# Quantised cross-attention: the transposes of each query tile in two DMAs of 24 blocks instead of four of 12

## The chip, the cores and the metric

The kernel is one program on one core of a Trainium2 chip. The metric is the device time of one execution in microseconds (us). The kernel before takes 3723.18 us (median of 3 runs, 3721.86 to 3725.31). One more execution was taken with the hardware profiler.

## The reference, cut to what matters

Two layers of gated cross-attention and mixture-of-experts follow one another. The change lies in the cross-attention of the second layer: 16 heads of 16 dimensions, 800 queries (8 x 100) and all 11552 context rows (8 x 1444) as keys. Queries, keys and values are rounded to 8 bits, and so are the softmax's weights:

```python
q = _fq_sym(q, axis=-1)
k = _fq_sym(k, axis=-1)
v = _fq_sym(v, axis=2)
attn = jnp.einsum('bhqd,bhkd->bhqk', q, k)
attn = jax.nn.softmax(attn.astype(jnp.float32), axis=-1)
attn = _fq_unsigned(attn, axis=-1)      # q = clip(round(x / s), 0, 255) * s
out = jnp.einsum('bhqk,bhkd->bhqd', attn, v)
```

## The kernel before

`attention1` computes it in 100 tiles (`NTILE`). A tile is 128 queries of one head against all keys; 96 of them (`NMAIN`, 16 heads x `QT1` = 6) are main tiles, and the last four (`NLEFT`) hold the 32 remaining queries of four heads each. The keys are cut into `NR` = 4 key ranges of `RK` = 2888 keys, and each range into two units of 1536 and 1352 keys, so a tile has `NU` = 8 units. The loops are unrolled for each engine, and semaphores alone set the order between engines. For tile t and key range g the stages are:

1. TensorE, `scores` (L1641): three score matmuls for each unit (L1625; in the last four tiles L1636, 12 smaller ones). It waits until VectorE has read the unit before last, since there are two sets of three PSUM banks.
2. VectorE, `evacuate` (L1569): scales a unit into `sc` and takes its maximum, 8 instructions for a tile. `sc` holds six key ranges, so each second unit waits for an exponential (`exp_done`). `largest(t-1)` comes after unit 0 of tile t, and `bias(t-1)` (L1542) after unit 1: only then is the bias of tile t-1 known.
3. ScalarE, `exps` (L1512): the exponential of a key range, written as bytes to `pi[:, g]`. Its first one waits for `bias(t)`; each waits until the transpose of the previous tile's same range has landed (`pt_in[g]`), since `pi` has one buffer for each range.
4. SyncE, `turn` (L1440): a DMA transpose of `pi[:, g]` (as 16-bit pairs, 12 blocks of 128x128) to `pp[:, g]`, once the exponential is done and GpSimd has read the previous content.
5. GpSimd (L1498): converts `pp[:, g]` to bf16 in `pt[:, g]`, once the transpose has landed and TensorE has used the previous content.
6. TensorE, `weigh` (L1663): 12 value matmuls for each unit out of `pt[:, g]`. They run `VLAG` = 18 units behind the scores: with the scores of unit u of tile t+2 comes, right after them in the same queue, the value piece of unit u-2 of tile t. The piece of an even unit waits for the conversion of its range (`conv_done`).

SyncE's queue holds, besides the turns, the loads of the next head (`head`: keys L1417, queries L1419, values L1420; 15 times among the main tiles, after the turns of the second tile of a head) and, around the last four tiles, the loads of their keys (`left_keys`, L1426) and values (`left_values`, L1432), one of each behind one turn. All are taken in program order.

Of the kernel before, what the change touches and what calls it, by code (L numbers as in the profile page):

```python
# [18 lines left out]
I16 = mybir.dt.int16  # L19
# [57 lines left out]
def wait_apart(eng, sem, value, passed):  # L77


    eng.wait_ge(sem, value)  # L80
    eng.sem_inc(passed, 1)


def token_tiles(ap):

    full = ap[0:(NT - 1) * P, :].rearrange("(n p) d -> p n d", p=P)
    return full, ap[(NT - 1) * P:T, :]
# [887 lines left out]
NR = 4  # L975
# [379 lines left out]
def attention1(nc, ident, q_dram, nsq_dram, nsql_dram, k_dram, v_dram, sv_dram, Wp, bp, out):  # L1355
# [8 lines left out]
    with ExitStack() as ctx:  # L1364
        sp = Space(nc, ctx, "a1")
# [11 lines left out]
        pi = sp.sb("pi", [P, NR, NB * 2 * P], U8)  # L1377
        pp = sp.sb("pp", [P, NR, NB, P], I16)
# [18 lines left out]
        N_WEIGHTS, N_HEAD = 8 + NR, 16 * (2 + NR)  # L1397
        kv_in = (kv_in0, kv_in1)
        kl_in = [sp.sem(f"kl_in{g}") for g in range(NR)]
        pt_in = [sp.sem(f"pt_in{g}") for g in range(NR)]  # L1400
        block = ctx.enter_context(nc.Block())

        EXP0, CONV0, EVAC0, DONE0 = NPAIR, 2 * NR, 2, 2
# [2 lines left out]
        @block.sync  # L1406
        def _(sync):
            sync.dma_start(nsq[:, 0:NMAIN], nsq_dram).then_inc(w_in, 16)
            for i in range(4):
                sync.dma_start(nsq[32 * i:32 * i + 32, NMAIN:NTILE],  # L1410
                               nsql_dram.rearrange("t (l i) -> i t l", i=4)[i],
                               allow_slow_non_contiguous=True).then_inc(w_in, 16)
            sync.dma_start(svc[:, :], sv_dram.rearrange("(c p) a -> p (c a)", p=P),
                           allow_slow_non_contiguous=True).then_inc(w_in, 16)

            def head(h, par):
                sync.dma_start(kb[:, par, :], k_dram[h]).then_inc(kv_in[par], 16)  # L1417
                for g in range(NR):
                    sync.dma_start(qb[rng(g), par, g, :], q_dram[h]).then_inc(kv_in[par], 16)  # L1419
                sync.dma_start(vb[:, par].rearrange("p c d -> p (c d)"),  # L1420
                               v_dram[h].rearrange("p c d -> p (c d)")).then_inc(kv_in[par], 16)

            def left_keys(lt, g):
                if lt:
                    sync.wait_ge(a_done, DONE0 + NU * (NMAIN + lt - 1) + 2 * g + 2)
                sync.dma_start(kl[rng(g), :, :], k_dram[4 * lt:4 * lt + 4, rng(g), :].rearrange("h p n -> p h n")  # L1426
                               ).then_inc(kl_in[g], 16)

            def left_values(lt, g):
                if lt:  # L1430
                    sync.wait_ge(pv_done, 2 * NR + NR * (NMAIN + lt - 1) + g + 1)
                sync.dma_start(vl[:, :, g * CH:(g + 1) * CH, :].rearrange("p h c d -> p h (c d)"),  # L1432
                               v_dram[4 * lt:4 * lt + 4, :, g * CH:(g + 1) * CH, :].rearrange("h p c d -> p h (c d)")
                               ).then_inc(vl_in, 16)

            def turn(tile, g):

                wait_apart(sync, exp_done, EXP0 + NR * tile + g + 1, passed)
                wait_apart(sync, conv_done, CONV0 + NR * tile + g - NR + 1, passed)
                sync.dma_start_transpose(pp[:, g], pi[:, g, :].bitcast(I16)).then_inc(pt_in[g], 16)  # L1440

            def pair(hp, last):
                for par in range(2):
                    for qt in range(QT1):
                        tile = hp * (2 * QT1) + par * QT1 + qt
                        for g in range(NR):
                            turn(tile, g)
                            if last and par == 1 and qt == QT1 - 1:
                                left_keys(1, g)
                        if qt == 1 and not (last and par == 1):  # L1450

                            wait_apart(sync, pv_done, NR * tile + NR, passed)
                            head(2 * hp + par + 1, 1 - par)

            sync.wait_ge(set_up, 1)
            sync.wait_ge(q_cleared, 1)
            head(0, 0)
            for g in range(NR):
                sync.dma_start(ql[rng(g)], q_dram[:, :, QT1 * P:T].rearrange("h p t -> p h t")).then_inc(w_in, 16)
            sync.dma_start(wp[:, :, :], Wp.rearrange("(c p) n -> p c n", p=P)).then_inc(w_in, 16)  # L1460
            sync.dma_start(bpb[:, :], bp.to_broadcast([P, D])).then_inc(w_in, 16)
            for g in range(NR):
                left_keys(0, g)
                left_values(0, g)
            for hp in range(0, H1 // 2 - 1):
                pair(hp, False)
            pair(H1 // 2 - 1, True)
            for lt in range(NLEFT):
                for g in range(NR):
                    turn(NMAIN + lt, g)  # L1470
                    if lt + 2 < NLEFT:
                        left_keys(lt + 2, g)
                    if 1 <= lt:
                        left_values(lt, g)
            full, rest = token_tiles(out)
            sync.wait_ge(res_done, NT)
            sync.dma_start(full, res[:, 0:NT - 1, :]).then_inc(stored, 16)
            sync.dma_start(rest, res[0:TR, NT - 1, :]).then_inc(stored, 16)
            sync.wait_ge(stored, 32)

        @block.gpsimd
        def _(pool):

            pool.memset(qb[:, :, :, :], 0.0).then_inc(q_cleared, 1)
            pool.memset(vb[:, 1], 0.0).then_inc(pool_own, 1)
            pool.memset(pt[:, :, :, :, :], 0.0).then_inc(pool_own, 1)
            pool.memset(pi[:, :, RK:], 0).then_inc(pool_own, 1)
            pool.wait_ge(pool_own, 3)
            pool.nop().then_inc(set_up, 1)
            pool.nop().then_inc(conv_done, CONV0)  # L1490

            for i in range(0, NTILE // 2):
                for j in range(2):
                    tile = 2 * i + j
                    for g in range(NR):
                        wait_apart(pool, pt_in[g], 16 * (tile + 1), passed)
                        wait_apart(pool, pv_done, NR * tile + NR + g + 1, passed)
                        pool.tensor_scalar(pt[:, g], pp[:, g].bitcast(U8).rearrange("p b (q s) -> p b s q", s=2),  # L1498
                                           1.0, 0.0, ALU.mult, ALU.add).then_inc(conv_done, 1)

        @block.scalar
        def _(act):
            act.wait_ge(set_up, 1)
            act.nop().then_inc(exp_done, EXP0)

            def exps(tile, t, slot, k, first=False):
                act.wait_ge(bias_done, tile + 1)
                act.wait_ge(o_evac, EVAC0 + slot[1])
                for g in range(NR):
                    if not first:  # L1510
                        wait_apart(act, pt_in[g], 16 * tile, passed)
                    act.activation(pi[:, g, 0:RK], sc[:, (NR * t + g) % NPAIR, :], ACT.Exp,  # L1512
                                   bias=nb[:, t % 2:t % 2 + 1], scale=1.0,
                                   accum_out=sums[:, slot[0], k, g:g + 1]).then_inc(exp_done, 1)

            for t in range(2 * QT1):
                exps(t, t, (t // QT1, 0), t % QT1, first=(t == 0))
            for hp in range(1, H1 // 2):
                for t in range(2 * QT1):
                    exps(hp * (2 * QT1) + t, t, (t // QT1, 2 * hp + t // QT1 - 1), t % QT1)  # L1520
            for lt in range(NLEFT):
                exps(NMAIN + lt, NMAIN + lt, (2, 0), lt)
# [263 lines left out]
```

## Time and profile before

| | |
|---|---|
| median of the runs | 3723.18 us |
| profiled execution, whole | 3723.98 us |
| its span, first to last instruction | 3722.3 us |
| attention1, first evacuation to last | about 2118 to 3450 us |
| busy share of the span: TensorE / VectorE / ScalarE / GpSimd | 77 / 62 / 50 / 38 % |
| VectorE's evacuations (L1569) | 800, 1283.1 us |
| exponentials (L1512) | 400, 1076.1 us |
| conversions (L1498) | 400, 1092.6 us |
| DMA transposes (L1440) | 400, 3.7 us from issue to landing in the median |

The busy shares are means over the whole program, whose first 2000 us are other stages. In a timeline each row gives start, length, engine, line, operation, operands, how many instructions are merged, and in brackets the idle time of the engine before it and what ended that. PE is TensorE's matmuls, PEld its weight loads, DVE VectorE, ACT ScalarE, POOL GpSimd, SPq SyncE's queue.

### The profile page before, as it was taken

Reading aid. Unit: us, or ns where it says so; the run is one execution under the profiler, and the core shown is the slowest. Engines: PE = TensorE matmul, PEld = TensorE weight load, DVE = VectorE, ACT = ScalarE, POOL = GpSimd, SP = SyncE. Lnnn points to the kernel's source line nnn. Section 1 sums busy time; section 2 is a strip of 40 time slices with the busy share of each in tenths; the row PEclk is TensorE's granted clock in tenths of the full one; section 3 lists DMA queues with packets and bytes.
Section 4 is the critical chain, followed back from the end, with each engine's and each line's share of the span. In section 5 each row is a group of like instructions: output and inputs, shape, how many; then the busy total and the mean of one; then the engine's idle time right before and its main releaser. Section 6 shows DMA issues by size and latency. Waiting matters only on the chain. (4 is left out here: it accounts for less than half of the span.)

```text
span 3722.3 us, 58189 instructions
## 1 busy us (share of the span) xinstructions
PE 2881.2 (77%) x22280; PEld 1849.7 (50%) x22280; DVE 2317.8 (62%) x3745; ACT 1858.2 (50%) x2966; POOL 1398.1 (38%) x955
## 2 busy tenths in 40 slices
PE   6999999999999996867761476767666666666497
PEld 3657575756565665656650144444444444442354
DVE  3333343343433343228887499999999999995332
ACT  3444444354444442003330188888888888885110
POOL 1010101010101010005541288888888888885100
PEclk9999999999999997879985599999999999995698
DMA  3000000000000002322322478777777777779301
GB/s 103 18 19 1 19 1 19 1 19 2 18 2 18 2 1 73 128 84 64 91 54 87 87 136 154 137 140 139 139 150 139 140 139 145 144 125 200 86 30 53
DMA packets 716175, 289.12 MB, mean 78 GB/s; under 512 B 639906, under 2 KB 696770, under 8 KB 715542
## 3 DMA queue, kind: packets, MB, share of 16 engines
q1 hardware_dynamic: 715898, 285.40, 36.4%
q8 instruction: 177, 2.90, 0.3%
q14 instruction: 100, 0.82, 0.1%
HBM read 101.67 MB, written 25.55 MB: 34 GB/s over the span
## 5 line engine op out<-in xcount | busy, mean ns | idle before, releaser
L1569 DVE CUSTOM_DVE_ANT_0 a_sc<-a_banks,a_sq 128x1536 f32<-128x1536 f32 (+1 forms) x800 | 1283.1, 1655 | 51.3 <-PE a_banks L1636 36.4
L1512 ACT ACTIVATE a_pi<-a_sc,a_nb 128x2888 uint8<-128x2888 f32 x400 | 1076.1, 2691 | 273.6 <-DVE a_nb L1542 271.0
L1498 POOL TENSOR_SCALAR a_pt<-a_pp 128x3072 bf16<-128x3072 uint8 x400 | 1092.6, 2752 | 278.8 <-DMA a_pp<-a_pi 262.2
L1625 PE MATMUL a_banks<-a_kb,a_qb 128*128 128x512 f16 (+1 forms) x2304 | 614.1, 376 | 366.3 <-DVE a_mx L1569 365.7
L311 POOL TENSOR_SCALAR a_krow<-a_krow,a_kstat 128x128 f32<-128x128 f32 (+1 forms) x384 | 135.4, 372 | 1192.1 <-DVE a_kstat L475 1192.1
L1663 PEld LDWEIGHTS a_banks<-a_vb,a_pt 128*128 128x128 bf16 x9408 | 372.4, 96 | 219.4 <-DMA a_bpb<-in_bp 33.9
L1625 PEld LDWEIGHTS a_banks<-a_kb,a_qb 128*128 128x128 f16 x2304 | 164.4, 98 | 544.6 <-DVE a_mx L1569 438.2
L421 PE MATMUL a_banks<-a_V,a_PT 128*100 128x128 f32 (+1 forms) x3072 | 423.3, 278 | 7.2 <-DVE a_PT L525 3.8
L1663 PE MATMUL a_banks<-a_vb,a_pt 128*128 128x16 bf16 x9408 | 387.0, 170 | 42.9 <-DMA a_bpb<-in_bp 33.8
L421 PEld LDWEIGHTS a_banks<-a_V,a_PT 128*100 128x100 f32 (+1 forms) x3072 | 364.6, 168 | 73.3 <-issue 44.6
L365 PE MATMUL a_banks<-a_KT,a_QO 128*100 128x512 f32 (+1 forms) x768 | 376.6, 577 | 4.5 <-ACT a_KT L574 4.5
L530 DVE TENSOR_SCALAR a_orow<-a_banks,a_soft 100x128 f32<-100x128 f32 x128 | 44.9, 351 | 466.2 <-PE a_banks L421 466.2
L580 ACT ACTIVATE a_prob<-a_prob,a_soft 100x1444 f32<-100x1444 f32 x128 | 191.9, 1499 | 147.0 <-DVE a_soft L516 147.0
L410 PEld LDWEIGHTS a_banks<-all_ident,a_prob 100*128 100x128 f32 (+1 forms) x1536 | 156.6, 139 | 177.5 <-issue 68.8
L513 DVE CUSTOM_DVE_ANT_0 a_prob<-a_banks,a_mask 100x1444 f32<-100x1444 f32 x128 | 212.7, 1661 | 43.3 <-PE a_banks L365 42.9
L410 PE MATMUL a_banks<-all_ident,a_prob 100*128 100x100 f32 (+1 forms) x1536 | 200.8, 257 | 24.4 <-issue 24.4
L590 ACT COPY a_PT<-a_banks 128x400 f32<-128x400 f32 x128 | 63.0, 492 | 311.2 <-PE a_banks L410 311.2
L555 ACT ACTIVATE a_junk<-a_krow 128x128 f32<-128x128 f32 (+1 forms) x384 | 114.1, 298 | 154.1 <-DVE a_krow L481 154.1
L339 PE MATMUL a_banks<-a_wk,a_ctx 128*128 128x512 f32 (+1 forms) x384 | 183.5, 600 | 3.1 <-DMA a_ctx<-in_ctxT 3.1
L339 PE MATMUL a_banks<-a_wv,a_ctx 128*128 128x512 f32 (+1 forms) x384 | 181.6, 595 | 0.0
L481 DVE TENSOR_TENSOR a_krow<-a_banks,a_bk 128x512 f32<-128x512 f32 x96 | 66.3, 691 | 120.4 <-PE a_banks L339 120.4
L1144 PE MATMUL kv_kp<-kv_w,kv_ctx 128*128 128x256 f32 (+1 forms) x384 | 116.0, 430 | 24.6 <-DVE kv_kb L1209 10.5
(217 smaller groups left out, 3251.4 us busy)
## 6 DMA issues: line engine op xcount, KB each, us to landing
a_ctx<-in_ctxT SPq DMA_DIRECT2D x8, 1444.0 KB, 6.1
a_kb<-k_split SPq DMA_DIRECT2D x16, 722.0 KB, 4.5
a_kl<-k_split SPq DMA_DIRECT2D x16, 722.0 KB, 9.4
kv_ctx<-in_ctxT SPq DMA_DIRECT2D x20, 512.0 KB, 4.5
k_split<-kv_kT SPq DMA_DIRECT2D x80, 128.0 KB, 2.3
m_wi<-in_wi SPq DMA_DIRECT2D x8, 1024.0 KB, 7.8
m_wo<-in_wo SPq DMA_DIRECT2D x8, 1024.0 KB, 10.0
a_pp<-a_pi SPq DMA_TRANSPOSE x400, 3.7
```

The lines of the kernel that those rows point to most:

```text
L311: i = pool.tensor_scalar(krow[0:n, c, g * HD:(g + 1) * HD], krow[0:n, c, g * HD:(g + 1) * HD], kstat[0:n, 3, c * NKV + g:c * NKV + g + 1], ...
L339: mm = pe.matmul(SB[j][c % 3][0:n, :], cx[:, k, c * P:c * P + n], w[:, k, :], start=(k == 0), stop=(k == DC - 1))
L365: mm = pe.matmul(SB[h % 2][n][0:S, 0:w], QO[:, h, :], KT[:, h // G, at:at + w], start=True, stop=True)
L410: mm = pe.transpose(to[0:n, j * S:(j + 1) * S], prob[:, h % 2, c * P:c * P + n], ident[0:S, 0:S])
L421: mm = pe.matmul(BO[0:S, 0:HD], PT[0:n, g, j * S:(j + 1) * S], V[0:n, c, (h // G) * HD:(h // G + 1) * HD], start=(c == 0), stop=(c == KC - 1))
L513: dve.tensor_tensor_reduce(prob[:, h % 2, :], score_of[h % 2], maskt[:, :], 1.0, -HUGE, ALU.add, ALU.max, soft[:, 0, h:h + 1]).then_inc(ma ...
L580: act.activation(prob[:, h % 2, :], prob[:, h % 2, :], ACT.Exp, bias=soft[:, 1, h:h + 1], accum_out=soft[:, 2, h:h + 1]).then_inc(exp_done, 1)
L1498: pool.tensor_scalar(pt[:, g], pp[:, g].bitcast(U8).rearrange("p b (q s) -> p b s q", s=2), 1.0, 0.0, ALU.mult, ALU.add).then_inc(conv_don ...
L1512: act.activation(pi[:, g, 0:RK], sc[:, (NR * t + g) % NPAIR, :], ACT.Exp, bias=nb[:, t % 2:t % 2 + 1], scale=1.0, accum_out=sums[:, slot[0 ...
L1569: dve.tensor_tensor_reduce(sc[:, (NR * t + g) % NPAIR, UAT[s]:UAT[s] + w], flat[:, s * 3 * BANK:s * 3 * BANK + w], sq[:, t:t + 1].to_broad ...
L1625: mm = pe.matmul(psum[:, b, 0:w], qb[:, par, g, qt * P:(qt + 1) * P], kb[:, par, at:at + w], start=True, stop=True)
L1663: mm = pe.matmul(to, pt[0:rows, g, blk, c, :], values(g * CH + 2 * blk + c)[0:rows], start=(u == 0 and k == 0), stop=(u == NU - 1 and k == ...
```

## The change

SyncE issues no transpose for the even ranges. For an odd range it waits for that range's exponential and for its conversion of the previous tile, and then transposes two key ranges, g-1 and g, in one DMA of 24 blocks. There are two semaphores `pt_in` instead of four, and GpSimd's and ScalarE's waits for a range go to the semaphore of its pair. Exponentials, conversions and value pieces stay one for each key range, and all buffers keep their sizes.

```diff
--- before.py
+++ after.py
@@ -1397,7 +1397,7 @@
         N_WEIGHTS, N_HEAD = 8 + NR, 16 * (2 + NR)
         kv_in = (kv_in0, kv_in1)
         kl_in = [sp.sem(f"kl_in{g}") for g in range(NR)]
-        pt_in = [sp.sem(f"pt_in{g}") for g in range(NR)]
+        pt_in = [sp.sem(f"pt_in{g}") for g in range(NR // 2)]
         block = ctx.enter_context(nc.Block())
 
         EXP0, CONV0, EVAC0, DONE0 = NPAIR, 2 * NR, 2, 2
@@ -1435,9 +1435,13 @@
 
             def turn(tile, g):
 
+                if g % 2 == 0:
+                    return
                 wait_apart(sync, exp_done, EXP0 + NR * tile + g + 1, passed)
                 wait_apart(sync, conv_done, CONV0 + NR * tile + g - NR + 1, passed)
-                sync.dma_start_transpose(pp[:, g], pi[:, g, :].bitcast(I16)).then_inc(pt_in[g], 16)
+                sync.dma_start_transpose(pp[:, g - 1:g + 1].rearrange("p g b q -> p (g b) q"),
+                                         pi[:, g - 1:g + 1, :].rearrange("p g n -> p (g n)").bitcast(I16)
+                                         ).then_inc(pt_in[g // 2], 16)
 
             def pair(hp, last):
                 for par in range(2):
@@ -1493,7 +1497,7 @@
                 for j in range(2):
                     tile = 2 * i + j
                     for g in range(NR):
-                        wait_apart(pool, pt_in[g], 16 * (tile + 1), passed)
+                        wait_apart(pool, pt_in[g // 2], 16 * (tile + 1), passed)
                         wait_apart(pool, pv_done, NR * tile + NR + g + 1, passed)
                         pool.tensor_scalar(pt[:, g], pp[:, g].bitcast(U8).rearrange("p b (q s) -> p b s q", s=2),
                                            1.0, 0.0, ALU.mult, ALU.add).then_inc(conv_done, 1)
@@ -1508,7 +1512,7 @@
                 act.wait_ge(o_evac, EVAC0 + slot[1])
                 for g in range(NR):
                     if not first:
-                        wait_apart(act, pt_in[g], 16 * tile, passed)
+                        wait_apart(act, pt_in[g // 2], 16 * tile, passed)
                     act.activation(pi[:, g, 0:RK], sc[:, (NR * t + g) % NPAIR, :], ACT.Exp,
                                    bias=nb[:, t % 2:t % 2 + 1], scale=1.0,
                                    accum_out=sums[:, slot[0], k, g:g + 1]).then_inc(exp_done, 1)
```

## Rows read from the trace of the kernel before

**Rows 1.** Page, costliest groups: line, engine, tiles, count | busy us, mean ns | idle before.

```profile
L1569 DVE CUSTOM_DVE_ANT_0 a_sc<-a_banks,a_sq 128x1536 f32<-128x1536 f32 (+1 forms) x800 | 1283.1, 1655 | 51.3 <-PE a_banks L1636 36.4
L1512 ACT ACTIVATE a_pi<-a_sc,a_nb 128x2888 uint8<-128x2888 f32 x400 | 1076.1, 2691 | 273.6 <-DVE a_nb L1542 271.0
L1498 POOL TENSOR_SCALAR a_pt<-a_pp 128x3072 bf16<-128x3072 uint8 x400 | 1092.6, 2752 | 278.8 <-DMA a_pp<-a_pi 262.2
```

**Rows 2.** Waits from 2200 to 3340 us, VectorE, then TensorE: total us, times, longest.

```profile
DVE a_sc L1569 <- PE a_banks L1625: 0.3, 1, 0.3
...
PE a_banks L1625 <- DVE a_mx L1569: 342.3, 698, 0.7
```

**Rows 3.** Timeline, one tile, from its bias to its first value piece.

```profile
2504.47 0.14 DVE L1542 TENSOR_SCALAR a_nb<-a_top 128x1 f32<-128x1 f32 x1
...
2507.46 2.69 ACT L1512 ACTIVATE a_pi<-a_sc,a_nb 128x2888 uint8<-128x2888 f32 x1
...
2507.70 1.44 SPq L1440 DMA_TRANSPOSE a_pp<-a_pi  x1
...
2511.63 8.19 POOL L1498 TENSOR_SCALAR a_pt<-a_pp 128x3072 bf16<-128x3072 uint8 x3 [1.36 <-DMA a_pp<-a_pi]
...
2515.83 0.82 PE L1625 MATMUL a_banks<-a_kb,a_qb 128*128 128x512 f16 x3 [0.56 <-DVE a_mx L1569]
...
2516.28 0.57 PEld L1663 LDWEIGHTS a_banks<-a_vb,a_pt 128*128 128x128 bf16 x12
2516.49 0.45 PE L1663 MATMUL a_banks<-a_vb,a_pt 128*128 128x16 bf16 x12
2517.25 0.14 DVE L1542 TENSOR_SCALAR a_nb<-a_top 128x1 f32<-128x1 f32 x1
...
2517.39 0.74 PE L1625 MATMUL a_banks<-a_kb,a_qb 128*128 128x512 f16 x3 [0.45 <-DVE a_mx L1569]
...
2518.99 1.56 DVE L1569 CUSTOM_DVE_ANT_0 a_sc<-a_banks,a_sq 128x1352 f32<-128x1352 f32 x1
```

**Rows 4.** Windows around one transpose: length, engines' busy us, PEclk, DMA share, GB/s.

```profile
2508.50:2509.00 0.50, 0.45 (x13) 0.32 (x11) 0.50 (x1) 0.50 (x1) 0.50 (x1) 1.00 0.14 29
...
2508.50:2511.00 2.50, 1.56 (x29) 0.99 (x27) 2.50 (x5) 2.50 (x3) 1.77 (x1) 1.00 0.82 157
...
2509.50:2510.00 0.50, 0.49 (x3) 0.26 (x4) 0.50 (x1) 0.50 (x1) 0.50 (x1) 1.00 1.12 211
```

**Rows 5.** Issues and landings of transposes, 2200 to 3340 us: ns and us, min/median/max.

```profile
L1440 SPq DMA_TRANSPOSE a_pp<-a_pi x356: 1331/1432/3344, 2199.6 to 3337.8; - x178
...
DMA to landing us min/median/max: 3.6/3.7/6.8
```

**Rows 6.** Windows after a head's loads, columns as in Rows 4.

```profile
2552.50:2553.00 0.50, 0.18 (x1) 0.11 (x2) 0.50 (x3) 0.50 (x1) 0.00 (x0) 1.00 1.27 289
...
2556.80:2559.90 3.10, 3.10 (x31) 1.56 (x30) 2.77 (x5) 3.10 (x3) 3.10 (x2) 0.50 0.30 55
```

**Rows 7.** Timeline after the same loads: late conversion, TensorE's wait, VectorE's stall.

```profile
2553.31 10.90 POOL L1498 TENSOR_SCALAR a_pt<-a_pp 128x3072 bf16<-128x3072 uint8 x4 [4.21 <-DMA a_pp<-a_pi]
...
2554.50 0.82 PE L1625 MATMUL a_banks<-a_kb,a_qb 128*128 128x512 f16 x3 [0.56 <-DVE a_mx L1569]
...
2556.12 0.46 PE L1663 MATMUL a_banks<-a_vb,a_pt 128*128 128x16 bf16 x12 [0.79 <-POOL a_pt L1498]
...
2559.55 1.76 DVE L1569 CUSTOM_DVE_ANT_0 a_sc<-a_banks,a_sq 128x1536 f32<-128x1536 f32 x1 [0.33 <-PE a_banks L1625]
```

**Rows 8.** Waits of VectorE, 3340 to 3470 us, and of TensorE, 3340 to 3480 us.

```profile
DVE a_sc L1569 <- PE a_banks L1636: 36.4, 15, 11.8
...
PE a_banks L1663 <- DMA a_vl<-v_int: 26.0, 3, 11.6
PE a_banks L1636 <- DMA a_kl<-k_split: 14.8, 8, 3.2
```

**Rows 9.** Timeline of GpSimd and ScalarE at the end: last conversion, last exponential.

```profile
3458.88 2.75 POOL L1498 TENSOR_SCALAR a_pt<-a_pp 128x3072 bf16<-128x3072 uint8 x1 [0.42 <-DMA a_pp<-a_pi]
...
3447.93 2.69 ACT L1512 ACTIVATE a_pi<-a_sc,a_nb 128x2888 uint8<-128x2888 f32 x1
```

## Prediction

> **What bounds the kernel now.** The costliest groups of the page come first [rows 1]: the stage that changes has 800 evacuations on VectorE, 400 exponentials on ScalarE and 400 conversions on GpSimd. The three are busy for 1283, 1076 and 1093 us, but only VectorE has next to no idle time (51 us, of which 36 in the last four tiles); ScalarE waited 271 us for the bias, which is VectorE's, and GpSimd 262 us for transposes. The waits of the long middle [rows 2] say it more sharply: in 1140 us VectorE waited for TensorE once, for 0.3 us, while TensorE waited 698 times for VectorE. So VectorE bounds it. A tile lasts from one bias to the next, 2517.25 - 2504.47 = 12.78 us [rows 3], and every other engine has slack. The DMA transposes are off the bound. The question is not how much DMA time the change saves but how late the chain exponential, transpose, conversion, value piece may become before TensorE, whose queue holds the next scores behind the value piece, makes VectorE wait.
>
> **The slack of that chain** [rows 3]. The bias of tile t comes at 2504.47. Its first exponential ends where the second starts, at 2507.46. Its first conversion starts at 2511.63, which is 4.17 us later, and ends 2.75 us on [rows 1], at 2514.38. TensorE begins the value piece's weight loads at 2516.28, so the conversion is 1.90 us early. A value piece that ends L us late delays the scores behind it: it is over by 2516.94 (0.45 us from 2516.49), these scores start at 2517.39, last 0.74 us to 2518.13, and VectorE wants them at 2518.99. So L up to 0.45 + 0.86 = 1.3 us costs nothing; I take 1.2 for the semaphores between. Beyond it VectorE stalls by L - 1.2.
>
> **What the change removes.** 200 of 400 transposes as instructions: SyncE's queue held each for 1.43 us [rows 5]. SyncE is not on the path in the main tiles, so this saves nothing there. Waits that fall away (half of SyncE's) cost nothing now. The re-aimed waits of ScalarE bind later: `pi` of range 0 was free when its own turn landed, now when the pair has.
>
> **What it adds.** The first conversion of a tile now waits for the second exponential (2.69 us [rows 1]) and for a transpose of 24 blocks. One of 12 blocks lands after 3.7 us [rows 5]. Around it lies a window of 2.5 us with 157 GB/s, that is 393 KB (128 x 3072 bytes), and within it the rate is some 210 GB/s, so its data takes 1.87 us [rows 4]. So 1.83 us are issue and receipt and 1.87 us are data. I call x what a double one takes longer.
> - Low bound, x = 0.85: behind a head's loads, with descriptors waiting, a transpose moves at 289 GB/s [rows 6]; 786 KB are then 2.72 us, and 1.83 + 2.72 - 3.70 = 0.85.
> - High bound, x = 3.3: if data starts only once the whole issue is written, the doubled issue of 1.43 us is added, 1.87 + 1.43.
> - I take x = 1.87: all DMA engines are at work during a single transpose [rows 4], so twice the data takes twice the time. The issue begins at 2507.70 [rows 3] and the data at about 2508.93 (a DMA share of 0.14 up to 2509.00, where 1.12 is full [rows 4]), 1.2 us later, before the 1.43 us of the issue are over, so I let the start stay.
>
> The page DMA: Bandwidth & Descriptors of the Trainium skill gives, under Latency and other measured facts, 261 GB/s for a DMA transpose. As an estimate from that page 786 KB are 3.0 us and x is 1.1, where this trace has 210 GB/s; the main tiles' part of the sum below would be 38 us instead of 74.
>
> **The stall.** The first conversion ends 2.69 + x later, at 2517.07 + x; a value piece that was waiting is over about 0.5 us behind it (0.46 us in [rows 7]), at 2517.57 + x, where it was 2516.94: L = 0.63 + x = 2.5 us. Taken for one tile alone the stall is L - 1.2 = x - 0.57 = 1.3 us. But it doesn't recur in full. The stall of tile t falls after unit 2 of tile t+2, behind the bias of tile t+1, so tile t+1's exponentials are not shifted by it while its value pieces are: its deadline is later by that stall. Hence d(t) + d(t-1) = x - 0.57, and in the mean d = (x - 0.57)/2 = 0.65 us a tile. Seen as a loop: two tile periods hold bias, two exponentials, turn, conversion, value piece, scores, and seven evacuations up to the next bias but one.
>
> The third range has no stall of its own: its conversion ends 5.5 us (two conversions) after the first range's, and its value piece is due four units, half a tile or 6.4 us, after the first range's.
>
> **The clock.** TensorE then idles some 2 us at one stretch in each tile. Once in the main tiles a late conversion made it wait 0.79 us [rows 7], and right after, the granted clock was 0.50, the 1.2 GHz level, for at least 3.1 us [rows 6]. There the value piece ended 2.08 us after its scores began (2554.50 to 2556.58), where it is 1.11 in the tile above (2515.83 to 2516.94): L = 0.97, which by the sum above costs nothing. VectorE stalled 0.33 us. So the low clock adds 0.33 + 0.23 = 0.56 us to x - 0.57, or 0.28 us a tile after halving. There were 15 head loads and one such drop; the new idle is longer. I count it in half of the tiles, 0.14 us. Bounds: 0 and 0.28.
>
> **The sum.** Main tiles: 94 whose value pieces run beside main scores, x (0.65 + 0.14) = 74 us. Head loads, 15: the double turn of the next tile is queued behind 1.3 MB; in the tile shown the first turn's conversion started 4.21 us after GpSimd fell idle [rows 7]. The change issues that turn 2.7 us later, so most of the backlog has drained; I take 0.5 us each, 8 us, bounds 0 and 1.5 each. Their place in SyncE's queue, behind turn (tile, 3), stays.
> The end: in the last four tiles VectorE waits for keys (8 waits of TensorE) and values (11.6 us at once) [rows 8]. The even ranges' loads now stand ahead of the pair's turn, the bytes are the same, so I take 0 with bounds -15 and +15. At the very end the last two conversions come after one landing: before, the last exponential ended at 3450.62 and the last conversion at 3461.63 [rows 9]; now landing is 1.87 later and two conversions follow instead of one, 4.6 us, which nothing hides. I take 5 us.
> 74 + 8 + 5 = 87 us on the profiled 3723.98 gives 3811; the median of the runs is 0.8 us lower, within the rounding.
>
> **Rivals.**
> 1. *The stall as above, with its unknown x and clock* (forecast, 0.78): 3811, its own range 3737 (x = 0.85, no clock effect: 94 x 0.14 = 13) to 3887 (x = 3.3, clock every tile: 94 x 1.65 = 155, with 8).
> 2. *Slack swallows it* (0.08): same time. Needs x under about 0.57, that is, a double turn landing within 4.3 us. Then L is at most 1.2. For it speaks only that fixed costs are half of 3.7 us; against it the full DMA share during the data.
> 3. *Faster* (0.08): x under 0.57 as well, and in the last four tiles the keys and values of even ranges, now issued ahead of the turn, shorten the 36 us of waits [rows 8] by about a third: 3711. The mechanism decides only where the main tiles don't stall, as 0.2 us a tile already costs 19 us. The Trainium skill's page DMA: Bandwidth & Descriptors, Rules for kernel authors, tells to coalesce many small transfers into a large one, which is this direction; by it the four landings of 3.7 us in a tile become two of less than twice that. The trace agrees that 1.83 us of each is fixed, but this DMA time is not what VectorE waits for.
> 4. *ScalarE becomes the bound* (0.06): a range's exponential now waits for a pair. In [rows 3] the second exponential ends at 2510.15 (2507.46 + 2.69), 4.17 + 1.87 us on its pair has landed, at 2516.2, and the next tile's first exponential may start at its bias, 2517.25; about 1 us of slack for x = 1.87. With x = 3.3 and head loads ahead it runs out and adds a stall, since exponentials hand `sc` back to VectorE: about 1 us a tile more, 3900.
>
> **How the numbers follow.** 3811 is the likeliest case. The range for 8 in 10 is 3740 to 3890: it is that of case 1, and the cases 2 and 3 stay outside. This kernel's measurement can tell 0.2%, 7.4 us, from no change. Faster 0.08, same 0.08, slower 0.84.
>
> **What would show it.** Right: VectorE's evacuations wait for TensorE (L1625) once in most tiles, 0.5 to 1.5 us each, some 75 us in all; TensorE's L1663 waits for POOL about 2 us a tile; 200 transposes that land after about 5.6 us; first conversion about 8.7 us (4.17 + 2.69 + 1.87) after the first exponential's end; tile period 13.57 instead of 12.78 us; GpSimd's and ScalarE's busy time unchanged. A clock under 1.0 in the middle windows shows the clock's part. Wrong: landings under 4.5 us and no evacuation waits; ScalarE's waits for the DMA ahead of its exponentials; or waits of the last four tiles that change by more than 15 us.

## The result and the profile after

The changed kernel takes 3846.31 us (median of 4 runs, 3842.14 to 3850.79) against 3723.15 us before: ratio 1.033, interval 1.0313 to 1.0348. It is slower, by 123 us. The forecast was 3811 with a range of 3740 to 3890. The profiled execution has a span of 3840.4 us, 118.1 more than before. By the bias instructions, one for each tile, these lie as follows: the stage begins 3.6 us sooner (its start lies between 2127.8 and 2138.2 us in the profiles of this document, so this is chance), from the bias of tile 0 to that of tile 95 there are 1335.8 us instead of 1220.7 (+115.1), from there to the bias of tile 99 it is 87.9 instead of 87.5, and the rest of the program takes 6.1 us more.

The page's groups of the changed kernel, which answer to [rows 1] (line numbers have moved by 4):

```profile
L1573 DVE CUSTOM_DVE_ANT_0 a_sc<-a_banks,a_sq 128x1536 f32<-128x1536 f32 (+1 forms) x800 | 1292.3, 1656 | 154.0 <-PE a_banks L1629 115.2
L1516 ACT ACTIVATE a_pi<-a_sc,a_nb 128x2888 uint8<-128x2888 f32 x400 | 1076.1, 2691 | 387.2 <-DVE a_nb L1546 359.9
L1502 POOL TENSOR_SCALAR a_pt<-a_pp 128x3072 bf16<-128x3072 uint8 x400 | 1091.1, 2751 | 400.0 <-DMA a_pp<-a_pi 375.8
```

The three engines work as long as before. VectorE's idle time has grown from 51 to 154 us, and what ended most of it is TensorE's score matmuls. The waits from 2200 to 3340 us, for [rows 2], then the transposes in the same stretch, for [rows 5]:

```profile
POOL a_pt L1502 <- DMA a_pp<-a_pi: 247.0, 99, 6.6
...
PE a_banks L1629 <- DVE a_mx L1573: 179.6, 380, 0.7
PE a_banks L1667 <- POOL a_pt L1502: 156.3, 110, 4.1
DVE a_sc L1573 <- PE a_banks L1629: 88.9, 99, 3.3
```

```profile
L1442 SPq DMA_TRANSPOSE a_pp<-a_pi x162: 3565/3624/4688, 2203.0 to 3331.7; - x162
...
DMA to landing us min/median/max: 5.4/5.5/7.9
```

TensorE now waits 110 times for a conversion, up to 4.1 us, and VectorE 99 times for TensorE, 88.9 us, where it was once, 0.3 us. A double transpose lands after 5.5 us. SyncE's queue is held for 3.62 us by one, more than twice the 1.43 of a single one, so even the issue time for a tile is longer.

One of the tiles that stall, in time order:

```profile
2760.22 5.47 POOL L1502 TENSOR_SCALAR a_pt<-a_pp 128x3072 bf16<-128x3072 uint8 x2 [2.85 <-DMA a_pp<-a_pi]
2761.37 1.75 DVE L1573 CUSTOM_DVE_ANT_0 a_sc<-a_banks,a_sq 128x1536 f32<-128x1536 f32 x1
...
2763.03 0.49 PE L1667 MATMUL a_banks<-a_vb,a_pt 128*128 128x16 bf16 x12 [2.32 <-POOL a_pt L1502]
...
2763.37 1.29 PE L1629 MATMUL a_banks<-a_kb,a_qb 128*128 128x512 f16 x3
...
2764.70 1.57 DVE L1573 CUSTOM_DVE_ANT_0 a_sc<-a_banks,a_sq 128x1352 f32<-128x1352 f32 x1 [1.57 <-PE a_banks L1629]
...
2766.61 1.76 DVE L1573 CUSTOM_DVE_ANT_0 a_sc<-a_banks,a_sq 128x1536 f32<-128x1536 f32 x1 [0.34 <-PE a_banks L1629]
```

The conversion begins at 2760.22 and is over at 2762.97; only then does the value piece run, and behind it the scores that VectorE has wanted since 2763.12. These scores take 1.29 us instead of 0.74, as the clock has fallen: TensorE had idled 2.32 us, and its granted clock is 0.50, the 1.2 GHz level. VectorE stalls 1.57 us, and once more 0.34. The window of the low clock (columns as in [rows 4]), then the whole stretch in the kernel before and in the changed one:

```profile
2762.65:2769.40 6.75, 6.25 (x60) 3.23 (x60) 4.84 (x7) 6.75 (x5) 5.20 (x3) 0.50 0.51 98
```

```profile
2200.00:3340.00 1140.00, 792.95 (x10653) 489.17 (x10652) 1139.67 (x1644) 963.08 (x711) 969.85 (x356) 1.00 0.77 141
```

```profile
2200.00:3340.00 1140.00, 799.06 (x9735) 452.30 (x9734) 1051.27 (x1501) 881.03 (x651) 885.21 (x326) 0.88 0.66 129
```

Now the biases of five tiles in a row:

```profile
2761.31 0.15 DVE L1546 TENSOR_SCALAR a_nb<-a_top 128x1 f32<-128x1 f32 x1
...
2776.28 0.15 DVE L1546 TENSOR_SCALAR a_nb<-a_top 128x1 f32<-128x1 f32 x1
...
2789.07 0.15 DVE L1546 TENSOR_SCALAR a_nb<-a_top 128x1 f32<-128x1 f32 x1
...
2803.91 0.15 DVE L1546 TENSOR_SCALAR a_nb<-a_top 128x1 f32<-128x1 f32 x1
...
2816.69 0.15 DVE L1546 TENSOR_SCALAR a_nb<-a_top 128x1 f32<-128x1 f32 x1
```

The periods are 14.97, 12.79, 14.84 and 12.78 us: a tile with the whole stall, then one with none. That is d(t) + d(t-1) = constant in its plainest form. A pair of tiles is 2.2 and 2.1 us over two undisturbed ones here. Not all of the stage is so regular: 57 of the 96 main tiles stall at unit 3, some of them next to each other with parts of a stall. In the stretch from 2200 to 3340 us the granted clock is 0.88 on the mean, where it was 1.00.

### The profile page after: what moved, and what is told of

Same layout as the page of the kernel before. It is cut to its first block and busy times, and to the rows that moved or that the text cites. A ratio compares the mean times of both kernels' runs of the same rounds, so it can differ in the third digit from the quotient of the medians.

```text
span 3840.4 us, 57589 instructions
## 1 busy us (share of the span) xinstructions
PE 2973.4 (77%) x22280; PEld 1859.2 (48%) x22280; DVE 2329.8 (61%) x3745; ACT 1858.5 (48%) x2966; POOL 1396.6 (36%) x955
## 5 line engine op out<-in xcount | busy, mean ns | idle before, releaser
L1629 PE MATMUL a_banks<-a_kb,a_qb 128*128 128x512 f16 (+1 forms) x2304 | 705.5, 422 | 216.0 <-DVE a_mx L1573 210.4
L1667 PE MATMUL a_banks<-a_vb,a_pt 128*128 128x16 bf16 x9408 | 398.8, 172 | 219.1 <-POOL a_pt L1502 181.9
L1629 PEld LDWEIGHTS a_banks<-a_kb,a_qb 128*128 128x128 f16 x2304 | 176.5, 103 | 399.0 <-DVE a_mx L1573 265.1
```

The costliest lines, as they stand in the source:

```text
L1629: mm = pe.matmul(psum[:, b, 0:w], qb[:, par, g, qt * P:(qt + 1) * P], kb[:, par, at:at + w], start=True, stop=True)
L1667: mm = pe.matmul(to, pt[0:rows, g, blk, c, :], values(g * CH + 2 * blk + c)[0:rows], start=(u == 0 and k == 0), stop=(u == NU - 1 and k == ...
```

## The experiments

All times are medians, each ratio against runs of the kernel before on the same chip. "Main tiles" is the time from the bias of tile 0 to that of tile 95 in the profiled execution (1220.7 before, 1335.8 after). The theory (A) is that of the prediction; the first four runs divide the change and its remedy, the next four measure slack, clock and loads by themselves, the last three settle what those left open.

### The later issue alone

```diff
+                if g % 2 == 0:
+                    return
                 wait_apart(sync, exp_done, EXP0 + NR * tile + g + 1, passed)
                 wait_apart(sync, conv_done, CONV0 + NR * tile + g - NR + 1, passed)
-                sync.dma_start_transpose(pp[:, g], pi[:, g, :].bitcast(I16)).then_inc(pt_in[g], 16)
+                for k in (g - 1, g):
+                    sync.dma_start_transpose(pp[:, k], pi[:, k, :].bitcast(I16)).then_inc(pt_in[k], 16)
```

> The kernel before with four DMA transposes of 12 blocks for each tile, but the two of a pair issued one after the other, only once the odd range's exponential is done. It has the change's wait for the second exponential (2.69 us) and not its longer transfer (x = 0). Theory A (latency against the slack of the value piece): the first conversion ends 2.69 us later, L = 0.63 us, under the 1.2 us that cost nothing; evacuations wait for the score matmuls for less than 10 us in all, landings 3.7 us for the first of a pair and about 4.2 for the second, time 3724 to 3737. Rival B (each microsecond by which the first conversion moves costs half a microsecond a tile, the slack is used up already): 94 x 2.69 / 2 = 126 us, 3850. Rival C (it is the coarser hand-over itself): near the changed kernel, 3846.

3760.7 us against 3724.2, 1.0095 (1.0078 to 1.0112), main tiles 1248.3. The waits of VectorE, 2200 to 3340 us:

```profile
DVE a_sc L1572 <- PE a_banks L1628: 20.3, 42, 1.3
```

The expectation missed: +36 where at most 13 were given. 28 of these lie in the main tiles, and the rest of the program is 6.6 us longer. But 126 us of rival B and the changed kernel's 123 of rival C are far. So the wait for the second exponential uses up half of the free 1.2 us, and what is uneven does the rest: of the 15 tiles that stall at unit 3, 14 come behind a first turn that landed after 4.3 us or more, where the median is 3.75, and in 11 of them the scores are slow (clock 0.95 in the stretch). The other 87 us of the change come with its longer transfer.

### Half of the change: one pair double, the other ranges alone

```diff
-        pt_in = [sp.sem(f"pt_in{g}") for g in range(NR)]
+        pt_in = [sp.sem(f"pt_in{g}") for g in range(NR - 1)]
+        pair_of = (0, 0, 1, 2)          # the other run: (0, 1, 2, 2)
...
+                if g == 0:              # the other run: 2
+                    return
...
+                if g == 1:              # the other run: 3
+                    sync.dma_start_transpose(pp[:, g - 1:g + 1].rearrange("p g b q -> p (g b) q"),
+                                             pi[:, g - 1:g + 1, :].rearrange("p g n -> p (g n)").bitcast(I16)
+                                             ).then_inc(pt_in[pair_of[g]], 16)
...
```

> The kernel before with ranges 0 and 1 transposed in one DMA of 24 blocks and ranges 2 and 3 each in one of 12: half of the change. Theory A: only the first pair's conversion misses its value piece, so nearly the whole cost of the main tiles stays, evacuations wait about 100 us at unit 3 of a tile, 3825 to 3850. Rival D (both pairs cost alike): half, 3785.

> The kernel before with ranges 2 and 3 in one DMA of 24 blocks and ranges 0 and 1 each in one of 12: the other half. Theory A: the third conversion ends 2524.25 in the time of the tile shown in the rows, its value piece is L = 1.35 us late, 0.15 us over the free 1.2, and up to 0.56 more with the clock at its lower level; halved and times 94 that is 7 to 33 us, 3730 to 3756, and the stalls lie at unit 7 or 0 of a tile. Rival D (both pairs cost alike): 3785.

The first pair alone: 3852.8 us, 1.035 (1.0332 to 1.0368), main tiles 1346.2. The second pair alone: 3785.1 us, 1.0166 (1.0151 to 1.0181), main tiles 1280.9. The waits of VectorE in the first and in the second:

```profile
DVE a_sc L1577 <- PE a_banks L1633: 98.0, 98, 3.5
```

```profile
DVE a_sc L1577 <- PE a_banks L1633: 45.2, 79, 2.2
```

The first pair alone costs as much as the whole change (129 against 123 us), as forecast. The second alone costs 61, twice the expected upper end and what rival D gave for it, but the two don't add up, so D falls: once the first pair has stalled VectorE, the second pair's due time is later by that stall, and its own price vanishes. Where VectorE stalls bears this out: with the second pair alone 36 times at unit 7 and 40 times at unit 0 of a tile, in the changed kernel 5 and 3 times there. What the expectation had too small is at least the clock's part: at the lower level its L of 1.35 us costs 1.35 - 0.32 = 1.03 us a pair (the 0.32 is worked out below, 1.2 less 0.88), 48 us in all. Where the other 13 come from isn't shown.

### The changed kernel with more slack

```diff
-    VLAG = 2 * NU + 2
+    VLAG = 2 * NU + 4        # other runs: + 3, + 6
```

> The changed kernel with the value pieces two units further behind the scores (VLAG 20 in place of 18), which gives the chain exponential to value piece 3.2 us more. Theory A: no stall at units 3 and 4 any more; what stays is the end (about 6 us), 3725 to 3735. Rival E (exponentials waiting for landed pairs, or the DMA engines, bound the changed kernel): the time stays near 3846, as those waits don't know VLAG.

> The changed kernel with VLAG 19: 1.6 us more slack than the changed kernel, 1.6 less than with 20. Theory A: L = 0.63 + 1.8 - 1.6 = 0.83, at the lower clock 0.5 a pair, 24 us, with 15 head loads of about 1 us and 6 at the end, 3723 + 45 = 3768; 3740 if the clock stays up. A straight line between the neighbours (3846 and 3733) would give 3790.

With VLAG 20: 3733.0 us, 1.0026 (1.0015 to 1.0037), main tiles 1228.7. With 19: 3777.0 us, 1.0137 (1.0121 to 1.0153), main tiles 1265.6. The first is as theory A has it, the second 9 us over its 3768: one number that alters no DMA and no wait of ScalarE removes 113 of the 123 us, and half the step leaves 50, below the straight line's 67. This shows the mechanism: the value pieces behind the scores in TensorE's queue turn the transposes' latency into VectorE's stalls. Rival E falls as the bound of the changed kernel, though not quite, as the waits with VLAG 20 tell (2200 to 3340 us):

```profile
ACT a_pi L1516 <- DMA a_pp<-a_pi: 32.0, 23, 3.4
...
DVE a_sc L1573 <- ACT a_pi L1516: 2.8, 4, 1.3
DVE a_sc L1573 <- PE a_banks L1629: 2.1, 8, 0.3
```

> The kernel before, all else unchanged, with VLAG 20. It is the companion of the changed kernel with VLAG 20 (3733 us). Theory A: the kernel before has no stall that more slack could remove, so it stays at its time, 3722 to 3727, and the difference of 6 to 11 us between the two is what the double turns cost where they don't stall TensorE in the main tiles: the last four tiles and the end. Rival I (VLAG 20 itself costs, by a longer run-out at the end, and the double turns nothing): 3731 to 3735.

> The changed kernel with VLAG 22, another 3.2 us of slack after VLAG 20, whose first bias to bias of the last main tile took 1228.7 us against 1220.7 in the kernel before. Theory A: the last stalls (6 us, behind landings that come late) go, main tiles at 1221 us, and the rest, the last four tiles and the end, stays: 3727 to 3732. Rival (ScalarE's waits for landed pairs are the remaining 8 us): no better than 3733.

The kernel before with VLAG 20: 3721.6 against 3723.6, 0.9994 (0.9984 to 1.0003), no difference. The changed one with VLAG 22: 3739.6, 1.0036 (1.0024 to 1.0049), main tiles 1228.1. So VLAG 20 by itself does nothing, and with it double turns still cost 11 us (3733.0 - 3721.6). The waits with VLAG 22, 2200 to 3340 us:

```profile
ACT a_pi L1516 <- DMA a_pp<-a_pi: 40.7, 25, 3.6
...
DVE a_sc L1573 <- ACT a_pi L1516: 3.7, 4, 1.5
DVE a_sc L1573 <- PE a_banks L1629: 0.7, 4, 0.2
```

The expectation for VLAG 22 missed twice. The main tiles stay 7.4 us over 1220.7: over all of them VectorE waits 4.6 us for ScalarE, which waits for landed pairs, and 1.8 us for TensorE. So most of it is ScalarE's, and more lag doesn't reach that. And the end grew: from the bias of tile 99 to the last value piece it is 36.9 us, where VLAG 20 has 32.4, the changed kernel 30.0 and the kernel before 26.1. None of the versions tried beats the kernel before.

### The kernel before with less slack

```diff
-    VLAG = 2 * NU + 2
+    VLAG = 2 * NU
```

> The kernel before, its four turns as they were, with the value pieces two units closer behind the scores (VLAG 16 in place of 18): 3.17 us less for the chain exponential to value piece, and no change of any DMA. Theory A, refined by the first four runs: a value piece that ends L us late costs L - 1.2 in each pair of tiles at the full clock and L - 0.32 at the lower one (scores of 1.29 instead of 0.74 us and one more stall of 0.33). Here the conversion ends at 2514.38 against a due time 3.17 us earlier, L = 1.1: between 0 and 47 x 0.8 = 37 us, so 3724 to 3765, likeliest near the upper end as the waits bring the clock down; stalls at unit 1 and 2 of a tile in place of 3 and 4. Rival F (the cost of the change comes from the longer DMA itself, by its hold on the DMA engines or on SyncE's queue): no such DMA here, so no change, 3724.

3792.1 us against 3727.2, 1.0178 (1.0158 to 1.0198), main tiles 1286.3. The waits of VectorE, 2200 to 3340 us:

```profile
DVE a_sc L1569 <- PE a_banks L1625: 52.2, 75, 3.0
```

Rival F falls: the same kind of stall, 33 times at unit 1 and 41 times at unit 2 of a tile as forecast, appears with single transposes that land after 3.7 us as ever. The cost of 65 us is more than the 41 at most that I gave. Every third pair of tiles stood out, 2.0 to 3.8 us over two undisturbed ones where most others were under 1, and one pair in three has a head's loads. Hence the next two.

### The loads of the heads left out

```diff
-                        if qt == 1 and not (last and par == 1):
+                        if qt == 1 and par == 0 and hp == 0:
...
-                    pe.wait_ge(kv_in[h % 2], N_HEAD * (h // 2 + 1))
+                    pe.wait_ge(kv_in[h % 2], N_HEAD)
```

> The changed kernel with the loads of heads 2 to 15 left out (each head computes with the data of head 0 or 1, so the output is not the reference's). In the changed kernel the pairs of tiles with a head's loads are 3.6 to 4 us over two undisturbed tiles, the others 2.1. Theory A: the loads delay the next pair's turn, and without them all pairs are at 2.1: 15 x 1.6 = 24 us less, 3815 to 3830. Rival H (the excess of these pairs is the outputs of a head on VectorE, or SyncE's issue time spread evenly): less than 8 us, 3840.

> The kernel before with VLAG 16 (3792 us) and the loads of heads 2 to 15 left out (output not the reference's). With single turns the first turn after a head's loads is issued right behind them; the pairs of tiles there are 2.4 to 3.8 us over two undisturbed tiles, the others mostly 0.4. Theory: these are the loads, 15 x 2.5 = 37 us less, 3750 to 3760, which is inside what the slack's sum gave for L = 1.1. Rival: as in the changed kernel, where leaving them out saved 3 us: 3785 to 3792.

In the changed kernel: 3843.2 us, 3 less and within the intervals, main tiles 1336.6. My expectation failed and so did the idea behind it. In the kernel before with VLAG 16: 3767.0 us, 25 less than with the loads where 37 were expected, and outside the stated range too, main tiles 1261.3. There the loads do delay the first single turn, which is issued right behind them: in the median it lands after 5.0 us, without them after 3.7. The double one comes 2.7 us later, when most of the loads are through, and lands after 6.1 us instead of 5.5.

### TensorE kept busy in the gap

```diff
                 if s == 0:
+                    if WARM and g == 0 and 0 <= tile < NMAIN - 1:
+                        for _ in range(WARM):     # WARM = 10
+                            pe.matmul(psum[:, OB[1], 256:512], ql[:, 0:4, :].rearrange("p h t -> p (h t)"),
+                                      ql[:, 0:8, :].rearrange("p h t -> p (h t)"),
+                                      start=True, stop=True)
                     pe.wait_ge(conv_done, CONV0 + NR * tile + g + 1)
```

> The changed kernel with 10 matmuls of 256 columns on data at hand, results in a part of a bank that nobody reads, ahead of the first value piece of each main tile: about 1.07 us of work in a gap in which TensorE waits 2.3 us for the conversion, so that the granted clock may stay up. Theory A with the clock's part: where the clock stays at 1.0, a pair of tiles stalls x - 0.57 = 1.23 us instead of 2.1, 47 x 0.87 = 41 us less, 3805, no stalls at unit 4 of a tile. If the clock falls as often as before, 3846 or some us more. Rival G (the clock is a by-product and costs nothing, VectorE being the bound): 3846 with the clock up.

3823.7 us, 1.0261 (1.0245 to 1.0278), 23 less than the changed kernel, main tiles 1310.3, with 950 matmuls more. The granted clock from 2200 to 3340 us is 0.96, and a stalling tile now reads as follows:

```profile
2758.78 1.25 PE L1666 MATMUL a_banks<-a_ql 128*128 128x256 f16 x10
...
2761.93 0.46 PE L1673 MATMUL a_banks<-a_vb,a_pt 128*128 128x16 bf16 x12 [1.91 <-POOL a_pt L1503]
...
2762.25 0.73 PE L1630 MATMUL a_banks<-a_kb,a_qb 128*128 128x512 f16 x3
...
2763.02 1.57 DVE L1574 CUSTOM_DVE_ANT_0 a_sc<-a_banks,a_sq 128x1352 f32<-128x1352 f32 x1 [1.67 <-PE a_banks L1630]
```

```profile
2200.00:3340.00 1140.00, 851.86 (x10704) 512.85 (x10705) 1064.30 (x1523) 894.42 (x659) 900.26 (x331) 0.96 0.69 132
```

The scores take 0.73 us again instead of 1.29, and the second stall is gone. Work added to the engine that makes the bound wait made the kernel faster. Rival G falls: the clock is no by-product, it costs time. Of the 41 us expected 23 came, though the clock did stay up where it matters: 4 of the 54 tiles that stall at unit 3 have slow scores, where in the changed kernel it is 40 of 57, and 4 have the second stall, where it was 48. So 41 was too much for the clock. A part of the rest moved: at units 7 and 0, where the second pair is due, VectorE now waits 11 us instead of 3. That fits a first stall that is smaller and shifts the second pair's due time by less, but no run shows it.

## Why the prediction was right, and where it was off

**The bound and the slack.** Right. VectorE was the bound with no reserve, and the value piece's lateness is what reaches it. VLAG 20, 19 and 16 move the time without touching a DMA. The first conversion starts 8.7 us after the first exponential's end in the median, as forecast (4.2 before).

**x = 1.87.** Measured 5.5 - 3.7 = 1.8 us, and the data of a double turn moves at the single's rate:

```profile
2769.00:2771.00 2.00, 1.69 (x21) 0.68 (x19) 1.98 (x3) 2.00 (x3) 2.00 (x2) 0.89 1.13 216
```

The Trainium skill's page DMA: Bandwidth & Descriptors (Latency and other measured facts) gives 261 GB/s, from one kernel whose middle dimension was not contiguous; here it was 216 in mid-transfer, so the trace doesn't bear that figure out and the one from its own rows held. The same page of the Trainium skill has the rule on coalescing (Rules for kernel authors) that rival 3 leans on. Two landings of 5.5 us are indeed less than four of 3.7, yet the kernel is slower, since latency to the first conversion and not DMA time is what VectorE feels.

**The halving.** Right: with x = 1.8 a stalling pair should cost x - 0.57 = 1.23 us at the full clock, and the periods of 15 and 12.8 us in turn show that a stall gives the next tile its slack. The stalls come in every other tile, then, where the prediction's sign was one in most tiles and a period of 13.57 us; that was a mean.

**The clock: the step that was mis-sized.** I gave it 0.56 us in half of the tiles, halved to 0.14 us a tile, 13 us in all, read from one event [rows 7]. It was not the only late conversion, as the prediction has it: TensorE waited for one 8 times in the main tiles, two of them for 1.0 us and without a drop of the clock. In the changed kernel the clock has fallen before the scores begin in 37 of the 57 tiles that stall at unit 3: scores of 1.29 instead of 0.74 us, and a second stall of 0.33, together 0.88. A pair then costs 1.23 + 0.87 = 2.1 us, which is what the regular periods show. In all 47 pairs that would be 41 us. The run that kept TensorE busy got 25.5 us of the main tiles back (1335.8 - 1310.3). So the term is at least 25 us, in place of 13, and 41 is its upper end.

**The head loads.** Counted at 8 us, they cost some 3, by the run without them, which its intervals can't tell from nothing. The landing behind them is later by 0.6 us, near the 0.5 that I took, but that doesn't add up in full.

**A term that was missing.** 19 of 88 first pairs (tiles 2 to 89) landed after 7.0 to 7.9 us instead of 5.5, and two tiles around such a one took 29.3 us on the mean against 27.8 around the 58 that landed by 5.7 (11 lie between). The prediction had no term for it. I have its size only as what is left: 115.1 us of the main tiles less 99 for 47 pairs of 2.1 is 16. What coincides with them is told in the last section.

**The end.** Forecast 5 us, measured 6.1 in the rest of the program. Of these 3.9 lie up to the last value piece (30.0 us behind the bias of tile 99 instead of 26.1); what follows it took 256.2 to 260.7 us over all profiles, whatever the turns. For [rows 9]:

```profile
3573.66 5.47 POOL L1502 TENSOR_SCALAR a_pt<-a_pp 128x3072 bf16<-128x3072 uint8 x2 [0.97 <-DMA a_pp<-a_pi]
```

```profile
3559.84 2.69 ACT L1516 ACTIVATE a_pi<-a_sc,a_nb 128x2888 uint8<-128x2888 f32 x1
```

From the end of the last exponential to the end of the last conversion it is 3579.13 - 3562.53 = 16.6 us, where it was 11.0. The last four tiles themselves changed by 0.4 us, as taken.

**The sum again.** x with the halving is 47 x 1.23 = 58 us, where the forecast had 61. The main tiles took 115, so 57 are left for the clock and the late landings: 25 for the clock by its run and 32 that no run takes apart, or 41 and 16 by the periods. The end adds 6, and 3.6 fall away ahead of the stage: 118 us, the span's difference. It closes only because the late landings are what is left over. Against the forecast's 87 the clock is 12 to 28 us too small, the loads some 5 too large, and 16 to 32 us had no term.

**The rivals.** That slack swallows it and that it is faster would have needed landings within 4.3 us; they took 5.5. ScalarE as the bound shows only with more lag, as most of the 7 us in the main tiles that VLAG 22 couldn't remove; in the changed kernel itself VectorE waits for ScalarE once, 0.3 us, from 2200 to 3340 us.

## What to carry to other kernels

Before two transfers are made one, ask who waits for the first half. Here the DMA engines and the queue had room, and the merged transfer brought the first half 2.7 + 1.8 us later into a chain with about 3 us of room (1.9 of early arrival, 1.2 of double buffering). And when an in-order engine waits on such a chain, try its lag first: in the changed kernel one constant, VLAG, moved the time by 113 us. It only buys back what the lateness costs: where nothing was late, in the kernel before, the same step gave nothing.

## What the runs showed of the hardware

Landings came late where an instruction fetch met the end of their data. The double turn issued near 2697 landed after 7.1 us. Its traffic from 2697.0 to 2704.2 us, in 40 slices, then kinds with packets, MB and share of the engines, and then the traffic from 2139.0 to 2146.0 us, around a turn that landed after 5.5 us:

```profile
GB/s 0 0 0 0 0 0 91 223 219 209 209 212 218 216 215 216 222 218 218 216 216 218 212 215 222 183 171 30 92 0 0 0 0 0 0 0 131 215 218 205
...
q1 hardware_dynamic: 3644, 0.92, 66.7%
q8 instruction: 1, 0.02, 0.8%
```

```profile
q1 hardware_dynamic: 3104, 0.79, 58.5%
```

In the packets' records the one of the instruction queue has 16384 bytes and lasted 0.96 us, from 2702.07 to 2703.03, on one DMA engine, and the transpose's last completion packets, 4 bytes each, came behind it at 2703.01; all data was over by 2702.07. From there to the landing it is another 1.0 us, where a turn in time takes 0.4, and no record tells why. Such a fetch began 4.9 to 5.3 us after the issue, where the data ends, in all 19 late first pairs and in all 18 late second ones (tiles 2 to 89). Of the 139 other turns 8 had one there too and came in time. So late landings and fetches coincide, 37 of 37, but which holds up which isn't shown: 45 of the 89 such fetches in the main tiles begin in these 0.4 us, so they may themselves have waited for the data. No run here took the fetches away. Before, with single turns, the longest landing of [rows 5], 6.8 us, stood behind a head's loads, and the slack hid it.

A double transpose of 24 blocks held SyncE's queue for 3.62 us, 2.5 times the single's 1.43, about as long as its data moved. I had not expected more than twice.
